# Finer waits between products, later loads of folded tables, and another order in the last steps of a fused attention and feed-forward kernel

## What was changed

Four things are changed. (1) The gate product of a half waits only for the relu of the half before (its bank has been read), and the up product waits for VectorE's gated product of that half; relu in turn waits for the square that reads its buffer. (2) The first loads of folded keys and values (batch 1) are issued after steps 2 and 3 instead of 0 and 1. (3) In steps 61 and 62, which have no scores to make, TensorE attends before the first gate and up products, and VectorE adds the attention and finds the input's scale before its first gated product; the low part of the probabilities is taken a step earlier for them, the first half's maximum directly after its product, and in step 63 VectorE rounds both halves of the hidden tile. (4) The last down product is made in two halves of 256 columns, each finished and stored by itself.

```diff
+        last_y_ps = (y_ps[:, 0:DIM // 2], gu_ps[:, 0, 0, 0:DIM // 2])
...
-                    if s.has(-2):
+                    if s.opens(TILES + 1):
+                        for n in range(2):
+                            cols = slice(DIM // 2 * n, DIM // 2 * (n + 1))
+                            sp.wait_ge(y_done, TILES + n)
+                            sp.nop(nofuse=True)
+                            sp.dma_start(out[QUADS - 1, QUAD - 1, :, cols], y_sb[:, 1, cols]).then_inc(y_stored[1], 16)
+                    elif s.has(-2):
...
-                    if o == 0:
+                    if o == 2:
                         load_keys(1)
-                    if o == 1:
+                    if o == 3:
                         load_values(1)
...
                     at_end = s.opens(TILES - 1) and n == 1
-                    if at_end:
-
-                        act.wait_ge(square_done[0], TILES)
+
+                    wait(act, square_done[1 - n], s.count(n))
                     nc.scalar.activation(relu, last_gate_ps if at_end else gate_ps, ACT.Relu).then_inc(relu_done[n], 1)
...
-                    if s.has(-1) and not s.opens(TILES):
+                    if s.has(-1) and not s.opens(TILES) and not s.opens(TILES - 1):
                         unmark_hidden(s, -1)
...
-                    if not at_end:
-                        wait(pe, hidden_done[1 - n], s.count(n))
                     for m, w, done in ((0, w_gate, gate_done), (1, w_up, up_done)):
...
+                        elif m == 0:
+
+                            wait(pe, relu_done[1 - n], s.count(n))
+                        else:
+
+                            wait(pe, hidden_done[1 - n], s.count(n))
...
                 def down_last():
                     pe.wait_ge(y_done, TILES - 1)
-                    for q in range(4):
-                        pe.wait_ge(last_ready[q], 1)
-                        for c in range(4 * q, 4 * (q + 1)):
-                            last = nc.tensor.matmul(y_ps[:, :], hq_t[:, c, :], w_down[:, c, :], start=(c == 0), stop=(c == FC - 1))
-                    last.then_inc(down_done, 1)
+                    for n in range(2):
+                        for q in range(4):
+                            pe.wait_ge(last_ready[q], 1)
+                            for c in range(4 * q, 4 * (q + 1)):
+                                last = nc.tensor.matmul(last_y_ps[n], hq_t[:, c, :], w_down[:, c, DIM // 2 * n:DIM // 2 * (n + 1)],
+                                                        start=(c == 0), stop=(c == FC - 1))
+                        last.then_inc(down_done, 1)
 
                 def step(s):
+                    if s.has(1) and not s.has(3):
+                        attend(s, 1)
                     if s.has(0):
                         gate_up(s, 0)
-                    if s.has(1):
+                    if s.has(1) and s.has(3):
                         attend(s, 1)
...
+                def unmark_other_half(s, d):
+                    wait(dve, h_marked_done[1], s.through(d))
+
+                    wait(dve, hq_turned[1], s.turns_before(d))
+                    nc.vector.tensor_scalar(hq[:, HALF:FFN], h_marked[:, HALF:FFN], -ROUND, None, ALU.add).then_inc(hq_done[1], 1)
+
...
+                def finish_last(n):
+                    cols = slice(DIM // 2 * n, DIM // 2 * (n + 1))
+                    dve.wait_ge(down_done, TILES + n)
+                    if n == 0:
+                        dve.wait_ge(y_scale_done, TILES)
+
+                        dve.wait_ge(y_stored[1], 16 * (TILES // 2 - 1))
+                    nc.vector.scalar_tensor_tensor(y_sb[:, 1, cols], last_y_ps[n], y_scale[:, 1:2], x1[:, QUAD - 1, cols],
+                                                   ALU.mult, ALU.add).then_inc(y_done, 1)
...
                 def step(s):
-                    if s.has(1) and not s.opens(0) and not s.opens(1):
+                    if s.has(1) and not s.opens(0) and not s.opens(1) and s.has(3):
                         probs_low(s, 1)
-                    if s.has(-2) and not s.opens(TILES):
+                    if s.opens(TILES + 1):
+                        finish_last(0)
+                        finish_last(1)
+                    elif s.has(-2) and not s.opens(TILES):
                         finish(s, -2)
                     if s.has(3):
                         input_stats(s, 3)
                     if s.has(-1) and not s.opens(TILES):
                         unmark_hidden(s, -1)
+                    if s.opens(TILES - 1):
+                        unmark_other_half(s, -1)
+                    if s.has(1) and not s.has(3):
+                        add_attention(s, 1)
+                        input_scale(s, 1)
                     if s.has(0):
                         hidden_half(s, 0)
+                        if not s.has(3):
+                            top_half(s, 0)
                     if s.opens(0):
                         ternary(2, 2, w_down)
-                    if s.has(1):
+                    if s.has(1) and s.has(3):
                         add_attention(s, 1)
                         input_scale(s, 1)
                     if s.has(3):
                         top_scores(s, 3)
                     if s.has(1):
                         unmark_input(s, 1)
+                    if s.has(2) and not s.has(4):
+                        probs_low(s, 2)
                     if s.has(3):
                         shift_scores(s, 3)
-                    if s.has(0):
+                    if s.has(0) and s.has(3):
                         top_half(s, 0)
```

More of the change, by code:

```diff
@@ L564, in _ @@
                 last_steps(sp, step)
-                for n in range(2):
-                    sp.wait_ge(y_stored[n], 16 * TILES // 2)
+                sp.wait_ge(y_stored[0], 16 * TILES // 2)
+                sp.wait_ge(y_stored[1], 16 * (TILES // 2 + 1))
             @block.gpsimd
```

## The computation

```python
# x: (4, 2048, 512) f32, context: (4, 77, 384), 8 heads of 64, FFN width 2048
def attention(x, context):
    q = x @ Wq; k = context @ Wk; v = context @ Wv
    attn = softmax(q k^T * 64**-0.5)            # for each head
    return (attn v) @ Wo + bo
def bitlinear(x, w):                             # act_quant: 127 / rowmax|x|, round
    return act_quant(x) @ weight_quant(w).T      # weight_quant: ternary, unit mean|w|
x = x + tanh(g_xattn) * attention(layernorm(x), ctx_768)
n = layernorm(x)
h = square(relu(bitlinear(n, w_gate))) * bitlinear(n, w_up)
x = x + tanh(g_ffn) * bitlinear(h, w_down)
```

## The kernel as it stood

| | us |
|---|---|
| median of 3 executions | 1198.24 (1197.39 to 1198.71) |
| profiled execution, its own time | 1196.14 |
| span of the profile | 1194.3 |
| TensorE busy (PE) | 1177.5 (99%) |
| VectorE busy (DVE) | 1032.4 (86%) |
| ScalarE busy (ACT) | 868.4 (73%) |
| GpSimd busy (POOL) | 306.0 (26%) |

### One profiled run, no edit

The page is one execution under the profiler, slowest core; times in us unless marked ns, Lnnn a source line. Parts: engine busy times, 40 slices in busy tenths (PEclk is TensorE's granted clock), DMA queues, the critical chain, the costliest instruction groups (busy, mean ns, idle before and its releaser), DMA issues.

```text
span 1194.3 us, 18708 instructions
## 1 busy us (share of the span) xinstructions
PE 1177.5 (99%) x5859; PEld 744.1 (62%) x5859; DVE 1032.4 (86%) x2123; ACT 868.4 (73%) x928; POOL 306.0 (26%) x313
## 2 busy tenths in 40 slices
PE   8999999999999999999999999999999999999997
PEld 7656556666665666566666656665666666566653
DVE  4889898888988888888998888889898988888876
ACT  4877767776887677677877776776778677767763
POOL 3232222222442222222442222222244222222200
PEclk9999999999999999999999999999999999999999
DMA  9794644444444464344444464444444444444422
GB/s 359 253 291 122 159 97 106 98 110 94 99 112 102 126 158 114 93 108 97 101 102 103 109 186 99 101 114 98 102 97 110 96 97 112 102 98 101 97 65 58
DMA packets 286270, 144.62 MB, mean 121 GB/s; under 512 B 254509, under 2 KB 254893, under 8 KB 283684
## 3 DMA queue, kind: packets, MB, share of 16 engines
q1 hardware_dynamic: 286240, 144.32, 47.6%
q10 hardware_dynamic: 4, 0.00, 0.0%
HBM read 57.86 MB, written 24.35 MB: 69 GB/s over the span
## 4 chain that ended last, share of the span: by engine, by line
PE 88%; DVE 4%; DMA 3%; ACT 2%; issue 2%; POOL 0%; SPq 0%; DVEq 0%; ACTq 0%; POOLq 0%
PE gu_ps L1023 35%; PE o_ps L991 18%; PE y_ps L1037 17%; PE s_ps L66 17%; DMA v_scr<-x 2%; DMA w_down<-in_wu_t 1%; DVE half_max L1272 1%; PE gu_ps L1083 1%; DVE staged L1266 1%; PE gu_ps L1150 0%; ACT staged L754 0%; DMA planes_t<-planes 0%; PE y_ps L1053 0%; DVE w_gate L1407 0%; PE y_ps L1076 0%
## 5 line engine op out<-in xcount | busy, mean ns | idle before, releaser
L1023 PE MATMUL gu_ps<-w_gate,xq_t 128*128 128x512 bf16 x1016 | 240.9, 380 | 6.7 <-DVE staged L1266 6.7
L1023 PE MATMUL gu_ps<-w_up,xq_t 128*128 128x512 bf16 x1024 | 241.9, 379 | 0.0
L1037 PE MATMUL y_ps<-w_down,hq_t 128*128 128x512 bf16 x1008 | 228.0, 379 | 1.4 <-DMA hq_t<-staged 1.3
L991 PE MATMUL o_ps<-v_sb,pt_high 128*128 128x512 f32 (+1 forms) x640 | 213.0, 413 | 0.0
L1266 DVE TENSOR_TENSOR staged<-staged,gu_ps 128x1024 f32<-128x1024 f32 x128 | 155.6, 1215 | 58.7 <-ACT staged L760 58.7
L66 PE MATMUL s_ps<-a_sb,xf_high 128*128 128x308 f32 x1024 | 187.3, 305 | 0.0
L1023 PEld LDWEIGHTS gu_ps<-w_up,xq_t 128*128 128x128 bf16 x1024 | 100.1, 98 | 120.8 <-ACT staged L754 0.3
L620 POOL TENSOR_TENSOR rstd<-var_eps,neg_half 128x1 f32<-128x1 f32 x128 | 95.6, 747 | 307.3 <-DVE var_eps L1231 269.0
L1037 PEld LDWEIGHTS y_ps<-w_down,hq_t 128*128 128x128 bf16 x1008 | 98.6, 98 | 120.6 <-DMA hq_t<-staged 1.8
L797 ACT ACTIVATE staged<-staged,h_scale 128x1024 f32<-128x1024 f32 x126 | 137.9, 1141 | 46.3 <-DVE h_scale L1286 46.3
L1023 PEld LDWEIGHTS gu_ps<-w_gate,xq_t 128*128 128x128 bf16 x1016 | 94.3, 98 | 119.0 <-DMA xq_t<-xq 5.2
(11 more groups left out here) (142 smaller groups left out, 1439.9 us busy)
## 6 DMA issues: line engine op xcount, KB each, us to landing
xf_sb<-in_x_feat SPq DMA_DIRECT2D x64, 256.0 KB, 2.7
x_sb<-in_x_tok SPq DMA_DIRECT2D x64, 256.0 KB, 2.9
y<-staged SPq DMA_DIRECT2D x64, 256.0 KB, 2.1
staged<-in_wg_t SPq DMA_DIRECT2D x4, 1024.0 KB, 9.7
staged<-in_wd_t SPq DMA_DIRECT2D x4, 1024.0 KB, 7.3
folded<-a_scr SPq DMA_DIRECT2D x3, 1232.0 KB, 5.7
v_scr<-x SPq DMA_DIRECT2D x12, 256.0 KB, 3.4
folded<-v_scr SPq DMA_DIRECT2D x3, 1024.0 KB, 4.9
```

The costliest lines, as they stand in the source:

```text
L991: last = nc.tensor.matmul(o_ps[:, :], pt[0:rows, P * c:P * (c + 1)], v_sb[0:rows, v, c, :], start=(c == 0 and pt is pt_high and v == 0), s ...
L1023: last = nc.tensor.matmul(target[:, q, :], xq_t[:, s.par(0), c, :], w[:, c, cols], start=(c == 0), stop=(c == DC - 1))
L1037: last = nc.tensor.matmul(y_ps[:, :], hq_t[:, c, :], w_down[:, c, :], start=(c == 0), stop=(c == FC - 1))
```

## Expected

The prediction took TensorE to set the time, with room only in the opening and the last steps: 1198.24 - 3.2 - 3.1 = 1191.9 us, range 1189.2 to 1195.0.

## Timing with the edit

The kernel needs nearly the same time, 0.4% less.

The changed kernel takes 1193.49 us (median of 6 executions, 1191.10 to 1195.23), the kernel before beside it 1197.84 us (1197.29 to 1198.71): 4.35 us less, a ratio of 0.996 with a 95% interval of 0.9948 to 0.9972.

The account below looks back on a forecast made before the run.

Parts of the forecast that it names:

- the opening: Gate products of tiles 1 and 2 fill TensorE's 2.33 and 2.41 us gaps: about 3.2 of 4.74 us gained.
- the last steps: End of the kernel, chain over VectorE and ScalarE: three gains of about 2.1, 0.6 and 0.4 us, together about 3.1 us.
- Attending first: Near the end, attention statistics move into VectorE's 2.15 us idle time ahead of the gated product: about 2.1 us gained.
- The steady part: From about 127 to 1153 us TensorE has no idle time before its matmuls, so the relaxed wait gives nothing.
- the rest that would remain: Tiles 1 and 2: VectorE gets little faster, so some 1.5 us of TensorE's 4.74 us wait should stay.
- Later loads: Fold loads moved two steps later leave the first transposes alone: a few tenths of a us, counted within the 3.2 us.
- Rounding on VectorE in step 63: Moving the 1.04 us unmarking from ScalarE to VectorE lets the last relu start earlier: about 0.6 us gained.
- Last down product in halves: Very end: halving the final 0.75 us product on VectorE, first half's store started earlier, gives about 0.4 us.
- The strongest way to slower: Last 256-column matmuls cost 3.6 us more, keys' load delays transposes of tiles 2 and 3: about 1201 us; slower 0.02.

## Review

### Why the sum came out near, and which steps of it were wrong

The forecast was 1191.9 us, 6.3 us less than before, from 3.2 us in the opening and 3.1 us in the last steps. Measured were 4.35 us less. The direction and the range held, but the two terms did not: the opening gave about 0.5 us and the last steps 3.8 us. That the time still fell into the range is partly luck: the opening was over-priced by 2.7 us, and 0.7 us more than forecast from the last steps made up for some of it.

**Main cause of the outcome.** The gain comes from the last steps. From the down product of tile 58 to the end of the span the kernel took 72.42 us before and 68.64 us after, while the 57 steps ahead of it took 984.96 us in both. It comes from two parts of the change that pay only together: the relaxed waits (the gate product waits for ScalarE's relu of the half before, no longer for VectorE's gated product) and the attention taken ahead of the gate and up products in steps 61 and 62. With the relaxed waits alone these last steps took 72.45 us, with the earlier attention but the old wait 71.68 us, with the relaxed waits but the old order 71.34 us, and with both 68.64 us. The kernels of 71.68 and 71.34 us also have the last down product in halves, worth about 0.5 us, and VectorE's second rounding in step 63, worth another 0.53 us in the old order; these two account for the whole 1.08 us that the kernel of 71.34 us still gains. With the waits relaxed alone, the gate product of tile 63 waited 1.08 us for its transposed input, which VectorE's chain delivers; attending first makes VectorE deliver it earlier. Attending first alone puts the two gate and up halves back to back, and the old wait then held TensorE idle 1.74 and 1.73 us.

**The steady part gives nothing.** The forecast said so, since no idle time stands before TensorE's matmuls there. Right: 17.28 us a step with and without the change.

**Opening, 3.2 us forecast, about 0.5 us found.** The forecast let the gate product fill each of two gaps (2.33 us ahead of tile 1, 2.41 us ahead of tile 2) because the wait that the profile named would be gone. That step failed. TensorE was waiting for several things that come at nearly the same time, and the profile names only the last. Ahead of tile 1 the transposed input was issued at 103.65 us, and the gate product started at 106.11 us; VectorE's gated product, the old release, ended at 106.54 us. The new release came 0.43 us ahead of the old one, so an idle time of 2.33 us became 1.77 us. Ahead of tile 2 the gate product did start earlier, but TensorE ran into 0.18 us of waiting for the gated product and 1.09 us for the low part of the probabilities, which VectorE finished at 129.28 us. From VectorE's gated product to the down product of tile 1 it took 15.18 us before, and 14.72 to 14.74 us in every kernel with the relaxed waits. The forecast had put the rest that would remain at 1.5 us; by the brackets of the changed kernel it is 3.75 us. That the chain over VectorE sets the opening is supported, not proved. With 1.55 us of rounding taken from VectorE in step 0 that chain became 0.80 us shorter, and the down product of tile 1 kept its 14.72 us behind the gated product. But in that run a gate product also ran at the lower clock (3.38 us instead of 1.90), so the test is not clean.

**Later loads, a few tenths forecast inside that term.** Not shown. The kernel with the relaxed waits alone, its loads as before, has an opening of 14.74 us, the changed kernel 14.72 us. The transpose of the probabilities that the loads were to spare took 3.75 us before and 3.66 us after; with the old loads put back into the changed kernel it took 4.56 us, though no load was under way beside it.

**Attending first, 2.1 us forecast.** The mechanism was right (VectorE's statistics move into its idle time ahead of the gated product) and the size was too small: with the hidden scales of tiles 61 and 62 as marks, step 62 went from 15.20 to 12.05 us. The idle 2.15 us went, and 0.81 us for the low part of the probabilities moved out of this step too, which the forecast had not counted. The same idle time in step 61 gave nothing: the hidden scale of tile 61 comes 37.48 us behind the down product of tile 58 before and 37.33 us after. And the gain needs the relaxed waits, which the forecast had treated as a separate term; with the old wait put back it was nearly all lost (71.68 us of 72.42).

**Rounding on VectorE in step 63, 0.6 us forecast.** The forecast priced it on the old order and added it to the gain of the new one, and there it gives nothing. With the rounding back on ScalarE the last steps of the changed kernel took 68.69 us instead of 68.64. The relu, which the rounding was to let start earlier, waits there for TensorE's last gate product, with ScalarE idle for 0.88 us. From the hidden scale of tile 62 to that of tile 63 it is 10.55 us before and 10.60 us after. With the relaxed waits and this rounding but the old order of attention the same step is 10.02 us, so in the old order the rounding is worth 0.53 us, near the forecast.

**Last down product in halves, 0.4 us forecast.** About right: from its start to the end of the span 6.94 us before, 6.42 us after, a gain of 0.52 us. The strongest way to slower, matmuls of 256 columns that cost as much as those of 512, did not happen: 16 of them took 1.92 us, 3.63 us for the 16 of 512 columns before.

**What stays open.** The timed gains of the partial kernels are some tenths of a us larger than their stretches: 1.10 us against 0.41 us for the relaxed waits alone, 2.38 against 1.53 us with the old order. Less time at half clock may be the reason. The mean granted clock over the executions (their number in brackets) was 0.9990 (6), 0.9993 (10) and 0.9994 (10) in the changed kernel, the one with the old order and the one with the waits alone, 0.9979 (10) in the one with the old wait and 0.9982 (32) in the kernel before. That agrees with the idle times of 2.3 to 2.5 us, which among these five only the two with the old wait have in the opening. The executions at a mean clock of 1.000 bear on it too: there the kernel with the waits alone is not faster than the kernel before (medians 1197.26 us of 5 and 1197.13 us of 4), while the changed kernel is (1192.05 us, of 2). So the timed gain of the waits alone comes with the clock, as far as so few executions tell. The clock does not explain everything: the kernel with the old wait ran at no higher a mean clock than the kernel before and was still 1.54 us faster in its timed executions, where its last steps account for 0.74 us. What the rest is stays open.

### What to carry to other kernels

An idle time in the profile names the wait that ended last; before pricing its removal, look up when every other operand of the stalled instruction arrives, and then the next few instructions' operands too. Where an engine waits on a chain of other engines, relaxing its wait moves the idle time along, and reordering the chain alone leaves the old wait standing: try the two together and measure each alone. And price each part on the kernel that the other parts leave: the rounding was worth 0.53 us in the old order and nothing in the new one. Between two profiles whose openings differ by chance, compare stretches that begin and end at events of the kernel, not spans.

### What the hardware showed beyond the expectation

TensorE's clock falls to half after short idle times, and not each time. With the gate product waiting as before in the otherwise changed kernel, an idle time of 2.46 us was followed by the lower clock of 1.2 GHz, and eight 512-column matmuls took 3.56 us instead of 1.89 us; in the kernel before, idle times of 2.33 and 2.41 us left the clock at 2.4 GHz. The same was seen ahead of step 0. In the changed kernel's profiled execution TensorE stood idle for 3.15 us up to 25.86 us (1.69 us in the kernel before) and then ran at the lower clock, by its busy times in stretches of 4 us (stretch, length, PE, PEld, DVE, ACT, POOL, granted clock, DMA share, GB/s):

```profile
20.00:24.00 4.00, 2.45 (x17) 2.13 (x16) 1.16 (x3) 1.99 (x5) 1.05 (x2) 1.00 0.93 346
24.00:28.00 4.00, 2.15 (x9) 2.15 (x9) 3.86 (x6) 1.05 (x2) 1.10 (x2) 0.64 0.99 397
28.00:32.00 4.00, 4.00 (x18) 4.00 (x17) 1.64 (x4) 3.79 (x5) 0.00 (x0) 0.50 1.00 416
```

This is part of why its first gate product came 3.42 us later (90.36 against 86.94 us). The Trainium skill, on its page "TensorE: Matmul & The Clock Gate" (Part 1), gives these two rates, 1.2 and 2.4 GHz, as the clock's two states, and says that the number of slow matmuls at the start of a kernel varies between runs of the same kernel. The rows agree with the two rates (0.50 and 1.00 in whole stretches). What varies here is another thing, whether an idle time brings the lower clock at all: 2.41 us did not; 2.46 us did, and so did 2.44 us in the kernel with less of VectorE's rounding, where the eight matmuls took 3.38 us.

VectorE's two scaling instructions of 128x2048 elements took 4.08 us with a GpSimd memset of 1.80 us that started together with them, and 2.47 us in the kernel before without it.
